# Edge network over eight batches per core: v and u made in two groups, node layers for two batches at once, wide sums into PSUM, loads in another order

**Profiler page.** The page is one execution under the profiler, slowest core; times in us unless marked ns, Lnnn a source line. Parts: engine busy times, 40 slices in busy tenths (PEclk is TensorE's granted clock), DMA queues, the critical chain, the costliest instruction groups (busy, mean ns, idle before and its releaser), DMA issues.

```text
span 274.4 us, 3874 instructions; the slowest of 8 cores (271.2 to 274.4 us)
## 1 busy us (share of the span) xinstructions
PE 249.5 (91%) x630; PEld 110.8 (40%) x630; DVE 244.5 (89%) x1389; ACT 242.6 (88%) x897; POOL 224.3 (82%) x68
## 2 busy tenths in 40 slices
PE   5789599999899999999899998999899998999843
PEld 2243234444444434443344434443444443344322
DVE  4776399999989999799979999799979999799971
ACT  5558679999998999899998999989998999989961
POOL 2950999999999999999988997989988997980000
PEclk9999979999999999999999999999999999999985
DMA  3899999999999999999999999948787791000000
GB/s 61 216 385 281 324 294 306 297 351 285 293 315 310 304 325 319 357 332 344 347 322 343 342 338 337 328 166 326 263 304 271 265 295 57 0 10 0 0 0 10
DMA packets 7688, 68.76 MB, mean 251 GB/s; under 512 B 2543, under 2 KB 2992, under 8 KB 3696
## 3 DMA queue, kind: packets, MB, share of 16 engines
q1 hardware_dynamic: 7664, 68.52, 76.2%
HBM read 68.26 MB, written 0.26 MB: 250 GB/s over the span
## 4 chain that ended last, share of the span: by engine, by line
ACT 48%; PE 24%; DVE 14%; DMA 8%; SPq 4%; issue 1%
ACT prod L231 26%; PE z_ps L414 20%; ACT y_ring L224 20%; DVE z_ps L337 8%; DMA adj_wide<-adj_t 8%; DVE prod L346 5%; SPq L177 2%; ACT node L259 1%; SPq L171 1%; PE node_bank L441 1%; ACT vu L217 1%; PE node_bank L442 1%; PE vu_bank L402 0%; PE vu_bank L401 0%; PE node_bank L435 0%
## 5 line engine op out<-in xcount | busy, mean ns | idle before, releaser
L414 PE MATMUL z_ps<-y_ring,w_e_sb 128*128 128x512 f32 x512 | 233.1, 605 | 5.5 <-ACT y_ring L224 4.7
L202 POOL TENSOR_TENSOR y_ring<-vu 128x2048 f32<-128x2048 f32 (+1 forms) x63 | 223.8, 3578 | 13.6 <-PE z_ps L414 8.4
L337 DVE SCALAR_TENSOR_TENSOR z_ps<-z_ps,neg_b_e,adj_wide 128x128 f32<-128x128 f32 x640 | 179.1, 355 | 6.3 <-DMA adj_wide<-adj_t 5.2
L414 PEld LDWEIGHTS z_ps<-y_ring,w_e_sb 128*128 128x128 f32 x512 | 94.2, 192 | 123.6 <-issue 77.8
L231 ACT ACTIVATE prod<-prod 128x128 f32<-128x128 f32 x384 | 112.6, 299 | 13.6 <-DVE prod L346 13.6
L224 ACT ACTIVATE y_ring<-y_ring 128x2048 f32<-128x2048 f32 (+1 forms) x63 | 117.5, 1886 | 7.5 <-POOL y_ring L202 7.5
L337 DVE DVE_READ_ACCUMULATOR z_ps<-z_ps,neg_b_e,adj_wide 128x1 f32 x640 | 91.7, 143 | 0.0
L231 ACT ACTIVATION_READ_ACCUMULATOR prod<-prod 128x1 f32 x384 | 73.5, 191 | 0.0
L346 DVE SCALAR_TENSOR_TENSOR prod<-z_ps,neg_b_e,adj_wide 128x1024 f32<-128x1024 f32 x48 | 61.5, 1280 | 4.0 <-DMA adj_wide<-adj_t 2.2
L354 DVE TENSOR_SCALAR var<-total 128x1 f32<-128x1 f32 x8 | 1.2, 155 | 13.2 <-ACT squares L265 13.2
L441 PE MATMUL node_bank<-w_out_x,x_ones 65*128 65x64 f32 x16 | 3.7, 316 | 5.4 <-ACT node L259 5.4
(11 more groups left out here) (41 smaller groups left out, 42.6 us busy)
## 6 DMA issues: line engine op xcount, KB each, us to landing
adj_wide<-adj_t SPq DMA_DIRECT2D x31, 2048.0 KB, 22.2
adj_wide<-adj_t SPq DMA_DIRECT2D x4, 512.0 KB, 10.8
adj_nat<-adj_n SPq DMA_DIRECT2D x1, 512.0 KB, 16.1
x_ones<-x_t SPq DMA_DIRECT2D x1, 256.0 KB, 11.5
out<-y_out SPq DMA_DIRECT2D x8, 32.0 KB, 9.4
w_n_sb<-w_n SPq DMA_DIRECT2D x2, 64.0 KB
first_pack<-pack SPq DMA_DIRECT2D x1, 97.5 KB
w_e_sb<-w_e SPq DMA_DIRECT2D x1, 64.0 KB, 2.1
```

What stands on the lines that cost most here:

```text
L202: nc.gpsimd.tensor_tensor(y_ring[:, pair % Y_RING, lo:, :], v, u, ALU.add).then_inc(y_sum, 1)
L337: ins = nc.vector.scalar_tensor_tensor(out=e, in0=e, scalar=neg_b_e2[:], in1=adj_of(tile)[:, n, :], op0=ALU.max, op1=ALU.mult, accum_out=a ...
L414: nc.tensor.matmul(z, w_e2_sb[:], y, start=True, stop=True).then_inc(z_ready, 1)
```

**Old kernel.**

| | before |
|---|---|
| time, median of 3 runs (lowest to highest) | 277.09 us (274.99 to 292.63) |
| profiled execution: its own time, and span of its slowest core | 276.32 us, 274.4 us |
| spans of the eight cores | 271.2 to 274.4 us |
| granted TensorE clock, mean of each core | 0.971 to 0.989 |
| busy: TensorE (PE) | 249.5 us (91%) |
| busy: VectorE (DVE) | 244.5 us (89%) |
| busy: ScalarE (ACT) | 242.6 us (88%) |
| busy: GpSimd (POOL) | 224.3 us (82%) |
| moved by DMA | 68.76 MB, mean 251 GB/s |

**Computes.**

```python
e_in = concatenate([x_i, x_j], -1)                 # for each pair of nodes (i, j)
node2edge = relu(e_in @ W_e1 + b_e1)               # 128 x 128 edges, 128 wide
edge2edge = relu(node2edge @ W_e2 + b_e2)
out = einsum('bij,bijh->bjh', adj, edge2edge)      # weighted sum over i
out = relu(out @ W_n1 + b_n1)
out = relu(out @ W_n2 + b_n2)
out = concatenate([x, out], -1) @ W_out + b_out
x = layernorm(x + out)
```

**Modification.** The v and u of batch 0 are made as before. Those of batches 1 to 4 and of 5 to 7 are made in two groups, in batches 0 and 1, with one product and one copy for v and one for u of a group. Of the first tiles of batch 0, VectorE makes y of tile 0 and ScalarE that of tiles 1 and 2. The node layers and the normalisation run for the batches (0, 1), (2, 3), (4, 5), 6 and 7 in turn, in the batch after each group; their places in the orders of the engines move. ScalarE's sums of wide tiles go into PSUM, and one copy for a batch brings them to agg; in the last batch they go to agg directly, and its wide tiles are other ones. The host replicates the first four tiles of adj, and the loads come in another order. The normalisation's steps do the same work on one or two columns.

```diff
...
 WIDE = (2, 4, 6, 10, 12, 14)
+LAST_WIDE = (2, 4, 6, 9, 11, 13)
...
-PE_UV, PE_ROWS, PE_NODE = 1, 9, (4, 8, 13)
-ACT_UV, ACT_PREP, ACT_ROWS, ACT_NODE, ACT_ROOT = 1, 2, 6, (2, 5), 7
-DVE_NORM = (0, 1, 2, 3, 4)
...
+GROUPS = ((0, 1), (2, 3), (4, 5), (6,), (7,))
+UV_PARTS = ((1, 5), (5, 8))
+PE_UV, PE_ROWS, PE_NODE = ((0, 3), (1, 10)), (1, 6), (4, 7, 11)
+ACT_UV, ACT_PREP, ACT_ROWS, ACT_NODE, ACT_ROOT = ((0, 2), (1, 6)), (1, 1), (1, 4), (2, 4), 6
+DVE_NORM = (25, 26, 27, 29, 30)
...
-        vu = sb("vu", [H, 2, 2, N])
...
-        agg = sb("agg", [H, 2, N])
-        node1 = sb("node1", [H, N])
...
-        vu_ps = vu_bank[:, 0:2 * N]
+        act_bank = ps("act_bank", [H, BANK])
+        first_vu = act_bank[:, 0:2 * N]
+        wide_sums = act_bank[:, 2 * N:3 * N].rearrange("p (s t n) -> p s t n", s=2, n=TJ)
         node_bank = ps("node_bank", [H, BANK])
-        node_ps = node_bank[:, 0:N]
-        dev_ps = node_bank[:, N:N + F]
-        std2 = node_bank[:, N + F:N + F + 1]
+        node_ps = node_bank[:, 0:2 * N]
+        dev_ps = node_bank[:, 2 * N:2 * N + 2 * F]
+        std2 = node_bank[:, 2 * N + 2 * F:2 * N + 2 * F + 2]
...
+        ends = {group[-1] + 1: g for g, group in enumerate(GROUPS)}
         def wide(tile):
-            return tile % TILES in WIDE
+            return tile % TILES in (LAST_WIDE if tile // TILES == B - 1 else WIDE)
...
+        def vu_saves(b):
+
+            return 1 if b == 0 else 3 if b < UV_PARTS[1][0] else 5
...
             for t in range(CHUNK):
-                src = adj_t[0, t * TJ:(t + 1) * TJ, :].rearrange("j i -> (j i)")
-                sp.dma_start(adj_wide[:, 0, t].rearrange("p j i -> p (j i)"), src.partition_broadcast(H)
+                sp.dma_start(adj_wide[:, 0, t].rearrange("p j i -> p (j i)"), adj_first[t]
                              ).then_inc(first_adj_in[t], DMA)
-                if t == 1:
-                    sp.dma_start(x_ones[0:F], x_t).then_inc(x_in, DMA)
+            sp.dma_start(x_ones[0:F], x_t).then_inc(x_in, DMA)
             adj_chunk(1)
+            adj_chunk(2)
             for dst, src in node_weights:
                 sp.dma_start(dst, src).then_inc(node_weights_in, DMA)
+            adj_chunk(3)
             sp.dma_start(adj_nat[:], adj_n).then_inc(adj_nat_in, DMA)
-            for c in range(2, CHUNKS):
+            for c in range(4, CHUNKS):
                 adj_chunk(c)
...
+                pool.wait_ge(vu_saved, vu_saves(b))
...
+                    if pair == PAIRS + 1:
                         pool.wait_ge(node_weights_in, DMA * len(node_weights))
                         nc.gpsimd.tensor_tensor(w_out_x[0:F], w_out_x[0:F], eye_sb[:], ALU.add
                                                 ).then_inc(eye_added, 1)
...
+            def save_first_vu():
+                act.wait_ge(vu_done, 1)
+                nc.scalar.activation(vu[:, :, 0, :], first_vu.rearrange("p (s i) -> p s i", s=2), ACT.Copy
                                      ).then_inc(vu_saved, 1)
+
+            def save_vu(part, side):
+                lo, hi = UV_PARTS[part]
+                act.wait_ge(vu_done, 2 + 2 * part + side)
+                nc.scalar.activation(vu[:, side, lo:hi, :].rearrange("p b i -> p (b i)"),
+                                     node_bank[:, 0:(hi - lo) * N], ACT.Copy).then_inc(vu_saved, 1)
...
-                    ins = nc.scalar.activation(p, p, ACT.Copy,
-                                               accum_out=agg[:, b % 2, t * TJ + n:t * TJ + n + 1])
+                    if b == B - 1:
+                        to = agg[:, b, t * TJ + n:t * TJ + n + 1]
+                    else:
+                        to = wide_sums[:, b % 2, WIDE.index(t), n:n + 1]
+                    ins = nc.scalar.activation(p, p, ACT.Copy, accum_out=to)
...
+            def save_wide(b):
+                act.wait_ge(wide_summed, wides(TILES * (b + 1) - 1))
+                to = agg[:, b, :].rearrange("p (a t n) -> p a t n", a=2, n=2 * TJ)[:, :, 1:4, 0:TJ]
+                nc.scalar.activation(to, wide_sums[:, b % 2, 0:len(WIDE), :].rearrange(
+                    "p (a t) n -> p a t n", a=2), ACT.Copy).then_inc(wide_saved, 1)
...
+            def node_relu(g, layer):
...
+                cols = len(GROUPS[g]) * N
+                act.wait_ge(node_mm, 3 * g + layer + 1)
+                nc.scalar.activation(dst[:, 0:cols], node_ps[:, 0:cols], ACT.Relu, bias=bias[:]
+                                     ).then_inc(node_act, 1)
...
+                size = len(GROUPS[g])
+                act.wait_ge(node_mm, 3 * g + 3)
+                if g:
+                    act.wait_ge(norm_step, NORM * g)
+                for k in range(size):
+                    ins = nc.scalar.activation(squares[:, k, :], dev_ps[:, k * F:(k + 1) * F], ACT.Square,
+                                               accum_out=total[:, k:k + 1])
+                ins.then_inc(squared, 1)
...
+            save_first_vu()
             act.wait_ge(vu_saved, 1)
-            for tile in range(1, FIRST_Y, 2):
+            for tile in range(1, FIRST_Y):
                 for n in range(TJ):
                     ins = nc.scalar.activation(y_ring[:, tile // 2, tile % 2 * TJ + n, :], vu[:, 0, 0, :],
-                                               ACT.Relu, bias=vu[:, 0, 1, tile * TJ + n:tile * TJ + n + 1])
+                                               ACT.Relu, bias=vu[:, 1, 0, tile * TJ + n:tile * TJ + n + 1])
                     if n % HALF == HALF - 1:
                         ins.then_inc(first_y_act, 1)
+            act.wait_ge(edge_weights_in, DMA * len(edge_weights))
             relu_y(FIRST_Y // 2)
             for b in range(B):
                 for p in range(PAIRS):
                     pair = PAIRS * b + p
                     if pair + 2 < PAIRS * B:
                         relu_y(pair + 2)
+                    if b and p == 0:
+                        save_wide(b - 1)
+                    if b in ends and p in ACT_NODE:
+                        node_relu(ends[b], ACT_NODE.index(p))
+                    if b in ends and p == ACT_ROOT:
+                        root(ends[b])
+                    for part, (at_b, at_p) in enumerate(ACT_UV):
+                        if b == at_b and p in (at_p, at_p + 1):
+                            save_vu(part, p - at_p)
+                    if (b, p) == ACT_PREP:
+                        prepare()
+                    if (b, p) == ACT_ROWS:
+                        save_rows()
                     for tile in (2 * pair, 2 * pair + 1):
                         if wide(tile):
                             sum_wide(tile)
-                    if p == ACT_UV and b + 1 < B:
-                        save_vu(b + 1)
-                    if b == 0 and p == ACT_PREP:
-                        prepare()
-                    if b == 0 and p == ACT_ROWS:
-                        save_rows()
-                    if b and p in ACT_NODE:
-                        node_relu(b - 1, ACT_NODE.index(p))
-                    if b and p == ACT_ROOT:
-                        root(b - 1)
-            node_relu(B - 1, 0)
-            node_relu(B - 1, 1)
-            root(B - 1)
+            node_relu(LAST, 0)
+            node_relu(LAST, 1)
+            root(LAST)
...
             dve.wait_ge(edge_weights_in, DMA * len(edge_weights))
             nc.vector.tensor_scalar(neg_b_e2[:], b_e2_sb[:], -1.0, None, ALU.mult).then_inc(neg_b_set, 1)
+
+            dve.wait_ge(vu_saved, 1)
+            for n in range(TJ):
+                ins = nc.vector.tensor_scalar(y_ring[:, 0, n, :], first_vu[:, 0:N], vu[:, 1, 0, n:n + 1], 0.0,
+                                              ALU.add, ALU.max)
+                if n % HALF == HALF - 1:
+                    ins.then_inc(first_y_dve, 1)
...
+            def norm(g, step):
+                size = len(GROUPS[g])
...
                             wide_whole(tile)
                         for step, at in enumerate(DVE_NORM):
-                            if b >= 2 and at == 2 * t + half:
-                                norm(b - 2, step)
-            for b in (B - 2, B - 1):
-                for step in range(NORM):
-                    norm(b, step)
+                            if b in ends and at == 2 * t + half:
+                                norm(ends[b], step)
+            for step in range(NORM):
+                norm(LAST, step)
...
+            def first_vu_products():
+                pe.wait_ge(first_pack_in, DMA)
+                nc.tensor.matmul(first_vu[:, 0:N], w_v, first_x, start=True, stop=True)
+                nc.tensor.matmul(first_vu[:, N:2 * N], w_u, first_x, start=True, stop=True).then_inc(vu_done, 1)
+
+            def vu_products(part, side):
+                lo, hi = UV_PARTS[part]
+                if part == 0 and side == 0:
                     pe.wait_ge(x_in, DMA)
                     pe.wait_ge(ones_set, 1)
-                if b:
-                    pe.wait_ge(vu_saved, b)
-                nodes = x_ones[:, b, :] if b else first_x
```

(145 more changed lines are left out.)

80 lines of the change are left out of this document (24 added, 56 removed).

**After the run.** The edit cost 1.9% of the run time.

The kernel after takes 282.43 us (median of 4 runs, 280.46 to 300.02), the kernel before 277.19 us. The ratio of after to before is 1.0188, with a 95% interval of 1.0138 to 1.0237: 1.9% slower. The highest times of both come from runs in which one die was slowed; the ratio leaves such runs out, and without them the times lie between 280.5 and 283.5 us after and between 275.0 and 277.3 us before.

A forecast was written before the change was run, and what follows sets the result against it. Outside the start and the end no single engine was taken to bound the kernel, engines waiting for one another in fixed orders; 4.5 + 6.5 + 2 = 13 us off 277.1 gave about 264 us, range 258 to 271 us.

The forecast's parts named there:

- the start: Load of adj's third chunk, asked for right behind the second: VectorE's 5.2 us of idling for such loads shrinks, 4.5 us off.
- the batches: VectorE's 13.2 us of waiting for ScalarE's squares at the normalisation's first step: half should come back, 6.5 us.
- the end: Between last sums and first node product: batch 6's normalisation moves into batch 7, product's first half done early, some 2 us off.
- That step now comes five times instead of eight, late in a batch: Normalisation's first step, where VectorE waits for ScalarE's squares: fewer visits, among the reasons given for 6.5 us back.
- the danger: ScalarE's 336 sums into PSUM: only 0.04 us more each, on 0.29 us, would use up the 13 us and bring 277 us.
- so I take 4.5 us off: Loads of batch 0: asking for adj's third chunk earlier and moving other loads back was to save 4.5 us.
- it now runs inside batch 7: Normalisation of batch 6, earlier between last sums and first node product: moved into batch 7, part of some 2 us saved.

**Why the prediction was wrong.**

The forecast was 264 us, 13 us off 277.1: 4.5 at the start, 6.5 in the batches, 2 at the end. The kernel took 282.4 us, 5 us more than before.

**The main cause.** The normalisation's first step, var = total * a + b on VectorE, went from one column (128x1) to two (128x2) as node layers were run for two batches at once, and in that form it was held until the end of one of GpSimd's 3.6 us additions. The three instructions took 3.58, 2.52 and 2.51 us where a 128x1 one takes 0.15, and each ended 0.02 to 0.03 us behind the end of a GpSimd addition, on all eight cores. With that step written one column at a time, and nothing else changed, the kernel took 272.4 us in place of 282.4 (ratio to the kernel before 0.9866), and the five batches in the middle took 7.9 us less, as much as the step had cost. With a reciprocal over the same two columns in its place, which computes something else, a single run took 271.8 us. And the kernel before, with an unused second column added to that step, went from 276.4 to 297.3 us. VectorE sets the pace in these batches, so each of its stops is paid in full.

The Trainium skill, page "SBUF — State Buffer", section "Who interferes with whom", says that VectorE and GpSimd share a pair of SBUF ports under an exclusive lock held for a whole instruction, and that `tensor_scalar` can enter a 2-port mode that needs it. The Trainium skill's page "VectorE: DVE Perf Modes", section "Mode 2×_2P", adds that the mode wants its operands in SBUF and splits the access in half along its outermost dimension longer than one, which a single element does not have. The trace agrees in each point that it shows: one element is free to go (0.15 us), two wait (2.5 to 3.6 us), two take 0.17 us with GpSimd done, and 64 that come from PSUM take 0.28 us beside GpSimd's additions. That it is a port, and not something else that both need, no run shows by itself.

**The batches (6.5 us forecast).** The step that failed is "That step now comes five times instead of eight, late in a batch", from which half of VectorE's 13.2 us of waiting was to come back. It counted the step's visits and put at nothing what the step costs when it carries two columns. The wait for the squares did fall, from 13.2 to 8.6 us, 4.6 and not 6.5, but the step's own time rose from 1.2 to 8.9 us. From tile 2 of batch 2 to tile 2 of batch 7 the kernel before took 155.8 us, the kernel after 158.7, and with the step column by column it was 150.7: a batch without node layers then takes 28.9 us and one with them 30.9 (from tile 2 of batch 3 at 115.64 us to that of batch 4 at 144.51 and of batch 5 at 175.44), against 31.2 for each batch before. So without the two-column step the batches would have given 5.1 us, near the forecast, but in part by luck. 2.1 of the 5.1 us come from the sums into PSUM, which the forecast left without a price and named as the danger: one comes every 0.25 us in place of 0.29, and with the sums back in SBUF, the step column by column, the same five batches took 152.8 us (the kernel 275.5 in place of 272.4).

**A wait that was not seen (none forecast).** The v and u of batches 5 to 7 pass through one bank in two halves, and TensorE, in its fixed order, stood behind tile 12 of batch 1 until ScalarE had copied the first half out, which stood behind the sums of a wide tile. VectorE then lost 3.4 us between tiles 12 and 14, and 5.1 us or more on the cores whose granted clock fell to 0.80 or less in that stretch. With that copy one place earlier, on top of the column-by-column step, the kernel went from 272.4 to 269.3 us.

**The start (4.5 us forecast).** The step "so I take 4.5 us off" failed: it took the wait for one load as gone for good. The wait for the third chunk did go away, but VectorE, 2.5 us ahead at tile 10 of batch 0, then waited 2.1 us for a later chunk and was 0.3 us ahead at tile 2 of batch 1 (53.10 against 53.37 us). That is on the slowest cores, which give the time; the median of the eight cores was 1.7 us ahead there (49.9 against 51.6 us). The profile's page shows the DMA engines at 9 tenths or more from the third of its 40 slices on until long past that point, in both kernels:

```profile
DMA  3899999999999999999999999948787791000000
DMA  4999999999999999999997887168787880000000
```

So the loads as a whole most likely set the pace until the second batch begins, whichever of them comes first. TensorE's new wait of 4.5 us for x in that stretch cost nothing: with the products that need x moved three tiles later the kernel took 282.9 us.

**The end (2 us forecast).** The time behind VectorE's last tile did fall, by 2.2 us: 274.4 - 265.0 = 9.4 us before and 278.7 - 271.5 = 7.2 after. But the step "it now runs inside batch 7" took the normalisation of batch 6 as free there. From tile 2 to the last tile of batch 7 VectorE took 27.46 us in place of 24.65, 1.9 of it idle in front of that normalisation, waiting for the squares. From tile 2 of batch 7 to the end it was 34.7 us against 34.1, so the end gave nothing.

Together, on the slowest cores of the profiled executions: up to tile 2 of batch 1 0.3 us less than before, in batch 1 1.1 us more, in batches 2 to 6 2.8 us more and from there to the end 0.6 us more. That is 278.7 us in place of 274.4. Without the two-column step batches 2 to 6 would have been 5.1 us shorter than before, where they came out 2.8 us longer.

**What to carry to other kernels.**

When VectorE and GpSimd both work all the time, look at each small VectorE instruction whose form a change alters, not only at how many there are: a `tensor_scalar` from SBUF to SBUF that goes from one to two elements for each partition can wait for a whole GpSimd instruction (3.58 of 3.6 us here). A tiny instruction with a mean of microseconds on the page is held by something: lay its end beside the ends of what the other engines run. A wait that is moved to another place, as the load at the start and the normalisation of batch 6 were here, is a gain only if nothing waits in the new place.

**What the runs showed of the hardware that was not expected.**

A VectorE `tensor_scalar` of 128x2 took from 0.17 us, with GpSimd done, to 6.65 us, with two GpSimd additions passing before it, though each of those is its own instruction of 3.6 us. A `tensor_scalar` of 128x64 out of PSUM took 0.28 us beside running additions. ScalarE's sum of 128 elements with the result into PSUM recurs every 0.25 us, into SBUF every 0.29 us.
